# The last step of a recurrent chain: another order and another engine for its four closing operations

**Profile.** One profiled execution on the slowest core, in us unless ns is written; L12 is line 12 of the kernel. 1 busy time (PEld: TensorE's weight loads), 2 busy tenths in 40 slices (PEclk: granted clock), 3 DMA queues, 4 the chain that ended last, 5 costly groups with the idle time before them and its releaser, 6 DMA issues.

```text
span 733.3 us, 24966 instructions
## 1 busy us (share of the span) xinstructions
PE 709.4 (97%) x10580; PEld 669.7 (91%) x10580; DVE 502.8 (69%) x1185; ACT 426.1 (58%) x1085; POOL 386.5 (53%) x486
## 2 busy tenths in 40 slices
PE   9999999699899999999999999999999999999995
PEld 8999997244799999999999999999999999999994
DVE  3686642663477777777777777777777777777774
ACT  2336435600366666666666766666666666666663
POOL 1400092001166666666676766767666666666664
PEclk9999999899999999999999999999999999999999
DMA  9964535254301010101010110101010110100010
GB/s 365 392 219 159 158 130 177 97 188 169 118 17 46 24 46 16 46 16 49 22 45 24 38 46 24 46 17 46 17 53 16 46 43 20 46 2 32 2 38 23
DMA packets 44239, 56.40 MB, mean 77 GB/s; under 512 B 2912, under 2 KB 36448, under 8 KB 43104
## 3 DMA queue, kind: packets, MB, share of 16 engines
q1 hardware_dynamic: 43552, 53.75, 20.7%
q10 hardware_dynamic: 576, 1.06, 0.4%
HBM read 29.63 MB, written 25.17 MB: 75 GB/s over the span
## 4 chain that ended last, share of the span: by engine, by line
PE 88%; DMA 4%; DVE 3%; ACT 2%; POOL 1%; issue 1%; SPq 0%; ACTq 0%; POOLq 0%; DVEq 0%
PE bank L688 88%; ACT bank L417 2%; DMA w1T<-in_w 2%; DMA x_rows<-X 1%; DVE h_hi L595 1%; DVE h_lo L622 1%; DVE p_state L595 1%; DMA E<-x_rows 1%; ACT outT L417 0%; POOL x_lo L385 0%; SPq L248 0%; SPq L239 0%; POOL w1sq L321 0%; POOLq L41 0%; POOL X L378 0%
## 5 line engine op out<-in xcount | busy, mean ns | idle before, releaser
L688 PE MATMUL bank<-x_hi,W_hi 128*128 128x128 f16 x1536 | 219.5, 219 | 4.0 <-POOL x_lo L385 2.6
L688 PE MATMUL bank<-x_hi,W_lo 128*128 128x128 f16 x1536 | 219.5, 219 | 0.0
L688 PE MATMUL bank<-h_hi,W_hi 128*128 128x128 f16 x1340 | 185.7, 219 | 0.8
L688 PE MATMUL bank<-h_hi,W_lo 128*128 128x128 f16 x1340 | 185.6, 219 | 0.0
L688 PEld LDWEIGHTS bank<-x_hi,W_hi 128*128 128x128 f16 x1536 | 150.2, 98 | 5.5 <-POOL x_lo L385 3.0
L688 PEld LDWEIGHTS bank<-x_hi,W_lo 128*128 128x128 f16 x1536 | 150.3, 98 | 0.0
L688 PE MATMUL bank<-x_lo,W_hi 128*128 128x128 f16 x1536 | 148.4, 219 | 0.0
L417 ACT ACTIVATE bank<-bank,small,undo_sum 128x128 f32<-128x128 f32 x286 | 106.2, 429 | 69.7 <-PE bank L688 68.8
L688 PEld LDWEIGHTS bank<-h_hi,W_hi 128*128 128x128 f16 x1340 | 130.7, 98 | 3.4 <-DVE h_hi L595 3.4
L688 PE MATMUL bank<-h_lo,W_hi 128*128 128x128 f16 x1340 | 129.6, 219 | 3.5 <-DVE h_lo L622 3.5
L688 PEld LDWEIGHTS bank<-h_hi,W_lo 128*128 128x128 f16 x1340 | 131.1, 98 | 0.0
(11 more groups left out here) (89 smaller groups left out, 1291.0 us busy)
## 6 DMA issues: line engine op xcount, KB each, us to landing
l_rows<-mod SPq DMA_DIRECT2D x32, 256.0 KB, 2.0
L1T<-l_rows SPq DMA_DIRECT2D x64, 128.0 KB, 2.1
x_rows<-X SPq DMA_DIRECT2D x30, 256.0 KB, 3.0
E<-x_rows SPq DMA_DIRECT2D x30, 256.0 KB
out_x<-X SPq DMA_DIRECT2D x15, 512.0 KB, 2.6
X<-in_x SPq DMA_DIRECT2D x3, 2048.0 KB, 26.0
E<-in_w SPq DMA_DIRECT2D x1, 1792.0 KB, 17.3
E<-in_w SPq DMA_DIRECT2D x1, 1536.0 KB, 13.8
```

What stands on the lines that cost most here:

```text
L688: return nc.tensor.matmul(dst, lhsT, rhs, start=start, stop=True, skip_group_check=True)
```

**Old kernel.**

| | before |
|---|---|
| time, median of 3 runs | 735.91 us |
| profiled execution, its own time | 735.19 us |
| its span in the trace | 733.3 us |
| TensorE busy | 709.4 us (97%) |
| VectorE busy | 502.8 us (69%) |
| ScalarE busy | 426.1 us (58%) |
| GpSimd busy | 386.5 us (53%) |
| mean granted TensorE clock | 0.994 |

**Reference program.**

```python
    def step(h, x_t):                                   # fourth layer
        fused = sigmoid(concat([x_t, h]) @ w_W + w_b)
        hidden_state, output_state = split(fused, 2)
        memory_state = x_t @ wx_W + wx_b + hidden_state * (h @ wh_W + wh_b)
        h_new = output_state * h + (1.0 - output_state) * tanh(memory_state)
        return h_new, h_new
    x = x + L0(x); x = x + L1(x); x = x + L2(x); x = x + L3(x)
```

**Patch.** For the last step only, three things differ. GpSimd multiplies X of step 63 by `undo` right after it has made that step's `x3_lo`, and VectorE multiplies the state of step 62 by `undo` into the other buffer of `h3`. Then VectorE makes the product `outT * h`, adds it to X, makes `om`, and subtracts `om` from X; the store of step 63 waits for that subtraction. GpSimd's product, sum and scaling of step 63 are gone, and so is VectorE's `new_latent`. Five semaphores are declared for it (left out of the diff below).

```diff
@@ -308,8 +313,10 @@
                     load_l1(t + SLOTS)
                 if t % GROUP == GROUP - 1 and t >= 2 * GROUP - 1:
                     store_out(t - 2 * GROUP + 1, t - GROUP + 1)
-            for t in range(T - GROUP, T):
+            for t in range(T - GROUP, T - 1):
                 store_out(t, t + 1)
+            sp.wait_ge(last_ready, 1)
+            sp.dma_start(out[:, T - 1, :, :], X[:, T - 1, :, :]).then_inc(stored, 16)
             sp.wait_ge(stored, 16 * (T // GROUP - 1 + GROUP))
 
         @block.gpsimd
@@ -367,7 +374,7 @@
                     residual_two(t + 2)
                 if t + 1 < T:
                     input_lo(t + 1)
-                if u >= 0:
+                if 0 <= u < T - 1:
                     x = flat(X[:, u, :, :])
                     pool.wait_ge(h3_ready, u + 1)
                     pool.tensor_tensor(x, x, h3[:, u % 2, :], ALU.add).then_inc(x4_sum, 1)
@@ -377,13 +384,17 @@
                     pool.wait_ge(h2_ready, t + 1)
                     pool.tensor_tensor(flat(X[:, t, :, :]), flat(X[:, t, :, :]), h2[:, t % 2, :], ALU.add
                                        ).then_inc(x3_ready, 1)
-                if 0 <= s < T:
+                if 0 <= s < T - 1:
                     pool.wait_ge(out_ready, s + 1)
                     pool.tensor_tensor(oh[:, :], outT[:, :], latent_into(s), ALU.mult).then_inc(oh_ready, 1)
                 if t < T:
                     pool.wait_ge(x3_hi_ready, t + 1)
                     pool.tensor_tensor(x3_lo[:, t % 2, :], flat(X[:, t, :, :]), x3_hi[:, t % 2, :], ALU.subtract
                                        ).then_inc(x3_lo_ready, 1)
+                if t == T - 1:
+                    x = flat(X[:, t, :, :])
+                    pool.wait_ge(x3_lo_ready, T)
+                    pool.tensor_scalar(x, x, undo[:, SA:SA + 1], None, ALU.mult).then_inc(last_x_ready, 1)
 
         @block.scalar
         def _(act):
@@ -624,15 +635,29 @@
             for t in range(T + 2):
                 s, u = t - 1, t - 2
                 h = state_into(t)
-                if u >= 0:
+                if u == T - 1:
+                    last_h, last_x = h3[:, u % 2, :], flat(X[:, u, :, :])
+                    dve.wait_ge(last_latent_ready, 1)
+                    dve.wait_ge(out_ready, T)
+                    nc.vector.tensor_tensor(last_h, outT[:, :], last_h, ALU.mult).then_inc(last_kept, 1)
+                    dve.wait_ge(last_kept, 1)
+                    dve.wait_ge(last_x_ready, 1)
+                    nc.vector.tensor_tensor(last_x, last_x, last_h, ALU.add).then_inc(last_summed, 1)
+                    dve.wait_ge(h2_ready, T)
+                    dve.wait_ge(m_ready, T)
+                    nc.vector.scalar_tensor_tensor(om, outT[:, :], 1.0, mT, ALU.subtract, ALU.mult
+                                                   ).then_inc(om_ready, 1)
+                    dve.wait_ge(om_ready, T)
+                    dve.wait_ge(last_summed, 1)
+                    nc.vector.tensor_tensor(last_x, last_x, om, ALU.subtract).then_inc(last_ready, 1)
+                elif u >= 0:
                     dve.wait_ge(h2_ready, min(t, T))
                     dve.wait_ge(m_ready, u + 1)
                     nc.vector.scalar_tensor_tensor(om, outT[:, :], 1.0, mT, ALU.subtract, ALU.mult
                                                    ).then_inc(om_ready, 1)
                     dve.wait_ge(om_ready, u + 1)
                     dve.wait_ge(oh_ready, u + 1)
-                    if u < T - 1:
-                        new_latent(h3_hi[:, :], latent_hi)
+                    new_latent(h3_hi[:, :], latent_hi)
                 if t < T:
                     dve.wait_ge(r_ready, t + 1)
                     nc.vector.tensor_tensor(rh_hi[:, :], rT, h, ALU.mult).then_inc(rh_hi_ready, 1)
@@ -640,12 +665,15 @@
                     dve.wait_ge(rh_ready, t + 1)
                     dve.wait_ge(rh_hi_ready, t + 1)
                     rest(rh_lo[:, :], rh, rh_hi[:, :], rh_lo_ready)
-                if u >= 0:
+                if 0 <= u < T - 1:
                     new_latent(h3[:, u % 2, :], h3_ready)
                     dve.wait_ge(h3_ready, u + 1)
-                    if u < T - 1:
-                        dve.wait_ge(latent_hi, u + 2)
-                        rest(h3_lo[:, :], h3[:, u % 2, :], h3_hi[:, :], latent_lo)
+                    dve.wait_ge(latent_hi, u + 2)
+                    rest(h3_lo[:, :], h3[:, u % 2, :], h3_hi[:, :], latent_lo)
+                    if u == T - 2:
+                        dve.wait_ge(x4_ready, T - 3)
+                        nc.vector.tensor_scalar(h3[:, (T - 1) % 2, :], h3[:, u % 2, :], undo[:, SA:SA + 1], None, ALU.mult
+                                                ).then_inc(last_latent_ready, 1)
                 if t < T:
                     dve.wait_ge(z_ready, t + 1)
                     nc.vector.scalar_tensor_tensor(keep[:, :], zT, 1.0, h, ALU.subtract, ALU.mult
```

More of the change, by code:

```diff
@@ L196, in build_kernel @@
         x4_ready = sem("x4_ready")
+        last_x_ready = sem("last_x_ready")
+        last_latent_ready = sem("last_latent_ready")
+        last_kept = sem("last_kept")
+        last_summed = sem("last_summed")
+        last_ready = sem("last_ready")
         stored = sem("stored")
```

**After the run.** About level: a run takes 0.22% less time than it did.

| | before | after |
|---|---|---|
| time, median (15 runs each) | 735.55 us | 733.98 us |
| ratio after / before | | 0.9978, 95% interval 0.9971 to 0.9985 |
| profiled execution, its own time | 735.19 us | 734.74 us |
| its span in the trace | 733.3 us | 732.9 us |
| mean granted TensorE clock of that execution | 0.994 | 0.991 |

The account below looks back on a forecast made before the run. TensorE was taken to bound the whole span, but the change to act on the chain after its last product. The store starting about 1.8 us earlier gave 735.91 - 1.8 = 734.1 us, range 733.0 to 735.4.

Parts of the forecast that it names:

- What bounds the end: After TensorE's last product, one chain of small operations runs alone for 2.77 us; about 2.1 us of store behind it stay.
- The terms: Behind mT only om and one subtraction stand, ending near 729.42 instead of 731.20; the store starts about 1.8 us earlier.
- Product and sum fit beside ScalarE's mT: After outT on VectorE, both at 0.42 us run from about 727.67 to 728.55, pushing om back some 0.12 us.
- The early scalings are free: VectorE's follows the state's low part, its next work over 2 us later; GpSimd waits there too; no cost expected.
- The way to a slower kernel: GpSimd's early scaling delays four VectorE operations making state 62, 4 x 0.92 us; about 736.8 us; chance 0.03 slower by over 0.3%.

**Why the prediction was right.**

The main cause of the gain is the shorter chain of operations from the end of ScalarE's last gate (outT) to the last store. In the traces it went from 3.61 to 1.78 us, 1.83 us less; the timed gain was 1.6 us (1.1 to 2.1). The prediction had 1.8 us and 734.1 us, and 733.98 us was measured. Both chain lengths came out again, 3.61 and 1.78 us, in the traces of the two kernels with unused products added ahead of the last step. That forecast and measurement of the time lie 0.1 us apart is in part luck: the forecast started from 735.91 us for the kernel before, 0.36 us above its median over 15 runs, and had the gain 0.2 us larger than it was timed, two errors that work against each other.

- *What bounds the end.* It said that behind TensorE's last product a chain of small operations runs alone and that the store of some 2.1 us behind it stays. The store is 2.1 us in both traces.
- *The terms.* With the scalings of the stream X and of the old state made ahead and nothing else the chain was 2.53 us (1.08 less); with the last sum on VectorE too 2.18 us (0.35 less); with product and sum ahead of om (the gated new memory) as well 1.78 us (0.40 less). These add to 1.83 us. Moving the last sum and scaling to VectorE and nothing else gave 2.64 us, so engine and early scaling are each worth about 1 us alone, but overlap: both act on the same last scaling.
- *Product and sum fit beside ScalarE's mT* (the tanh that om waits for). They were forecast at 0.42 us each. They took 0.43 and 0.42 us, and om began 0.90 us after outT's end in place of 0.84, so it was pushed back by 0.06 us and not by the 0.12 us forecast: om starts 0.34 us after the sum does, without waiting for the sum's end. With the scalings ahead and the new order, but product and sum left on GpSimd (0.72 us each), the chain was 2.19 us: 1.08 us of the gain come from the scalings, 0.34 us from the order on the old engines, and the last 0.41 us from VectorE. The Trainium skill, page "VectorE: DVE Perf Modes", section "The TRN2 errata — SBUF-src ops pay a fixed extra latency per instruction", gives (N+151)/0.96 ns for an fp32 tensor_tensor add, measured there at N = 512 and 2048; an estimate from it for N = 256 is 424 ns, and the trace agrees, with 425 ns for the sum.
- *The early scalings are free,* as far as the engines go. GpSimd's 0.92 us lay across VectorE operations of 0.43, 0.48 and 0.47 us that took 0.43, 0.48 and 0.48 us before, and h_lo, the low part of the state that TensorE takes up next, took 0.43 against 0.42 us. VectorE's scaling took 0.82 us and ended at 724.58; VectorE's next operation began at 727.57, on TensorE's sums. The way to a slower kernel, the four VectorE operations that make the state held up by whole scalings of GpSimd for some 736.8 us, did not occur.
- *What the forecast did not have.* TensorE's clock in the last step. In the profiled execution after, the same 72 products took 5.83 us in place of 4.21, which hides most of the gain in a comparison of the two spans (0.4 us). Filling TensorE's wait in front of them with 36 unused products left 4.21 us and a span of 731.8 us. Two further traces, both with the scalings made ahead, show the same half clock; the two without early scalings, of the kernel before and of the one with sum and scaling moved to VectorE alone, do not, nor does the one with the scalings ahead and product and sum on GpSimd. The lowest level of an execution's mean clock, which was not seen once the wait was filled, occurs in 8 of 28 executions of the kernel before and in 8 of 15 after, but the mean doesn't tell where the clock fell. So it may be scatter that both kernels have, or a price of the early scalings that the timed 1.6 us already contains; the runs do not decide it.

**What to carry to other kernels.**

At the end of a recurrence, list what each closing operation really depends on: here a scaling was distributive and could be made earlier, and a product and a sum needed one gate only, so that only what needs the last gate stayed behind it. Cost such a change by the stretch from the last shared event to the last operation, not by the difference of two spans: 1.83 us of gain showed as 0.4 us between two single traces. Parts that act on the same operation do not add: the scalings made ahead gave 1.08 us alone, the last sum and scaling on VectorE 0.97 us alone, and the scalings ahead with the last sum on VectorE 1.43 us (3.61 - 2.18).

**What the runs showed of the hardware.**

- The clock fell after a short wait late in a busy stretch, in some executions only. TensorE was idle for 2.33 us, took up work at a granted clock of 1.00, and 0.8 to 1.4 us later worked at 0.50 for about 3.4 us, in three traces; in three others the same wait of 2.33 us was followed by 1.00 throughout. The 72 products behind it took 5.8 us in place of 4.2. The Trainium skill, page "TensorE: Matmul & The Clock Gate", Part 1, lists two states, 1.2 and 2.4 GHz; these rows agree, with 0.50 and 1.00. The Trainium skill says in the same part that the number of matmuls at the lower clock at a kernel's start varies from run to run; the rows here are of a wait inside a kernel, where the outcome varies too.
- GpSimd and VectorE slow each other in some pairs of operations only. VectorE's scaling of 128x256 fp32 took 0.82 us beside a GpSimd sum and 0.35 us with GpSimd idle. GpSimd's sum took 0.96 to 0.97 us when it began beside h_lo and 0.72 us alone, while GpSimd's scaling beside VectorE operations with one input in PSUM cost neither anything (0.92 us as always). The Trainium skill, page "GPSIMD Engine Reference", section "1. Specifications", says that the SBUF interfaces are shared and contend with VectorE instructions that have two SBUF inputs or run in a 2-port mode. The rows on h_lo, with two SBUF inputs, and on the operations with one agree; in which mode VectorE's scaling ran no row shows.
